# FFN's first rows, the last modulation but one and the third column's end, each put at another place of a fused Mamba, attention and FFN kernel

## The chip, the cores and the metric

The kernel runs on one core of one Trainium2 chip. The metric is device time in microseconds (us) of one execution; before the change it is 2557.99 us, the median of three runs (2556.61 to 2558.02). The core has five engines that run their own instruction streams and meet in semaphores: PE (TensorE, matmuls), DVE (VectorE), ACT (ScalarE), POOL (GpSimd) and SP (SyncE, which only requests DMAs here).

## The reference, cut to what matters

Eight sequences of 512 tokens, 512 wide, in float32. Each is normalised; a state space layer gives `s`, and a block that takes the same normalised input gives `g`:

```
x_attn = rmsnorm(xn);  attn = causal_attention(x_attn)        # 16 heads of 32
mod    = 0.1 * tanh(attn @ A)                                 # 16 wide
h      = rmsnorm(xn)
gate   = silu(h @ W_in.T + (mod * (h @ A)) @ B)               # 2048 wide
up     = h @ W_up.T
ffn    = xn + (gate * up) @ W_down.T
out    = x + s * silu(ffn)
```

Products are made from halves (a high part in a reduced format and the remainder), so one product of the reference is three matmuls here: high by high, high by low, low by high.

## The kernel before, in words

The program has three stages one after the other: the state space layer (up to some 700 us), the attention of all eight sequences (up to some 1480 us), and the FFN. The change touches the last 70 us of attention, in which the first part of the FFN is already mixed in, and the first 30 us of the FFN.

**Attention** works by heads: 16 heads of 8 sequences make 128 heads, four heads are a wave (waves 0 to 31), and each head is three thirds. A list, `steps`, holds for each third what is done in it; `at(third, kind, number)` (line 1315) puts a step there, and every engine walks the same list and does its own share of each step. So a step that is put at another third moves on all engines at once. Third 347, for instance, is the last third of head 115. What belongs to one third, in that order: `weights` (the scores for the exponential, L1680 and L1682 on PE, the exponential L1782 and the cast L1787 on ACT), `largest` for a head six heads later (scores on PE, L1661; the maximum over them on DVE, L1846), `remainder` (L1853 on DVE: the low half of the exponentials), `mixed` (weights by values, L1699 and L1701 on PE), and then single steps. A matmul of `largest` writes one of two PSUM banks, and so waits for DVE's maximum two thirds before it.

The single steps that matter here:

- `modulation` of sequence b: four transposes of AM on PE (L1727), the tanh on ACT (L1810), `modulated` on DVE (L1888), `modulation_out`, two casts on ACT (L1815, L1816), `modulation_low` on DVE (L1893). AM is finished by DVE's sums over a wave (`inverse`, `divided`, `summed`, `gathered`; the last is L1870).
- `largest_in` of wave w: four transposes of the maxima on PE (L1669), a negation on ACT (L1766), then a small DMA that ACT requests (`largest_out`).
- `relaid`: SP's `relay(sp, w, n)` (line 1577) stores the projected Q (n = 0) or K (n = 1) of a wave to a scratch tensor (L1584) and loads it back in another layout (L1593). Behind the last wave's K, `ffn_sync` begins.
- `gate` and `up` of column q (0 to 3): the first columns of the FFN are worked during attention, six matmuls in one third and six in the next (L1712 to L1714), and one more for the modulation's part (L1721). A gate waits for its rows (`m_r[0]`: FH and FL, the two halves of the normalised input of sequence 0, 1 MB each) and for POOL's split of its weight slice (`m_so`, L1919, L1929 and L1932).

Steps that use PSUM banks 0 and 1 in turn (`bank_of`) wait until the step before them on the bank is read.

**The FFN** takes 128 columns. Each is 25 matmuls (`column`, L72 to L74 and L2137), an activation and two products on ACT and DVE (`product`, L2200 to L2232), and 12 matmuls that multiply by the down weights (`down`, L2161 to L2163). `ffn_order()` (line 1987) writes their order out by hand. `slice` splits the weights of one column, on ACT and DVE (L2193, L2219, L2221); column 4 needs slice 4, column 6 slice 6.

Of the kernel before, what the change touches and what calls it, by code (L numbers as in the profile page):

```python
# [24 lines left out]
def f32(ap):  # L25
    return ap.bitcast(F32)
# [6 lines left out]
def build(nc, x, WinT, convw, convb, WxT, Alog, dtb, outWT, Dp, ln1, ln2, WqT, WkT, Wv, Wo, Aw, Bw, WgT, WuT, WdT,  # L33
          ident, umask, arow, maskt, maskT, out):
    ctx = ExitStack()
    with ctx:
# [1275 lines left out]
        thirds, bank_of = {}, {}  # L1312
        EARLY = 4

        def at(third, kind, a, how=None):
            thirds.setdefault(third, []).append((kind, a, how))
# [16 lines left out]
        for b in range(NB):  # L1333
            t = 48 * b - 48

            for k, third in enumerate((-34, -26, -17, -8)):
                if b:
                    at(t + third, "scaled", b, k)
            for d, third, bank in ((0, -3, 0), (1, 0, 1), (2, 1, 0), (3, 3, 1)):
                bank_of["normal", b, d] = bank  # L1340
                if b:
                    at(t + third, "normal", b, d)
                    at(t + third + 1, "normal_low", b, d)
            for r, q, k in ((0, 4, 8), (1, 13, 20), (2, 24, 29), (3, 33, 38)):
                for n, third in ((0, q), (1, k)):
                    bank_of["project", 4 * b + r, n] = n
                    for c in range(4):
                        at(t + third + c, "project", 4 * b + r, (n, c))
                    at(t + third + 4, "project_low", 4 * b + r, n)
                    at(t + third + 5, "relaid", 4 * b + r, n)  # L1350
            for J, third in enumerate((14, 17, 26, 35)):
                bank_of["values", b, J] = 1
                at(t + third, "values", b, J)
                at(t + third + 1, "values_low", b, J)
                at(t + third + 3, "values_end", b, J)
            bank_of["low_rank", b] = 1
            at(t + 45, "low_rank", b)
            at(t + 91, "cleared", b)
            for w, third, bank in ((4 * b, 42, 0), (4 * b + 1, 54, 1), (4 * b + 2, 67, 0), (4 * b + 3, 78, 0)):
                bank_of["largest_in", w] = bank  # L1360
                at(t + third, "largest_in", w)
                at(t + third + 1, "largest_out", w)
                if w + 1 < 4 * NB:
                    at(12 * w + 17, "inverse", w)
                    at(12 * w + 19, "divided", w)
                    at(12 * w + 20, "summed", w)
                    at(12 * w + 21, "gathered", w)
            bank_of["modulation", b] = 0
            if b + 1 < NB:
                at(t + 107, "modulation", b)  # L1370
                at(t + 108, "modulated", b)
                at(t + 109, "modulation_out", b)
                at(t + 110, "modulation_low", b)

        t = 3 * HEADS - 48
        places = [third for third in range(t + 3, t + 48) if third % 12 != 5]
# [200 lines left out]
        def relay(sp, w, n):  # L1577

            r, u = w % 4, w % 2
            sp.wait_ge(a_ql, 2 * w + n + 1)  # L1580
            if w:
                sp.wait_ge(a_qk[n], qk_landed(w - 1))
            for i in range(2):
                sp.dma_start(f32(qk_d[n, r, i]), f32(QT[n][u][i][:, :])).then_inc(a_qo[n], 16)  # L1584
            if w == 1 and n == 0:

                sp.wait_ge(s_so, 16 * NB)
            if w >= 4:
                sp.wait_ge(a_wt, 12 * (w - 4) + 12)
                sp.wait_ge(a_nm, 16 * (w - 3))  # L1590
            sp.wait_ge(a_qo[n], 32 * w + 32)
            for slot in range(3):
                sp.dma_start(f32((QS, KS)[n][32 * slot:32 * slot + 32, 4 * r:4 * r + 4, :]),  # L1593
                             f32(qk_d[n, r, 1 if slot == (1, 2)[n] else 0]).rearrange("(j p) s -> p j s", p=32)).then_inc(a_qk[n], 16)
# [392 lines left out]
        def ffn_order():  # L1987


            yield "slice", 4  # L1990
            yield "sums", 4 * NB - 1
            yield "slice", 5
            yield "rows", 1
            yield "down", 0
            yield "down", 1
            yield "column", 4
            yield "modulation", NB - 1
            yield "product", 4
            yield "slice", 6
            yield "down", 2  # L2000
            yield "down", 3
            for half in range(2):
                for b in range(NB):
                    for f in range(8):
                        q = 64 * half + 8 * b + f
                        if q > EARLY:
                            yield "column", q
                            yield "product", q

                            if (f or b) and q < LAST - 1:  # L2010
                                yield "down", q - 1
                        if f == 0 and b and (half == 0 or b + 1 < NB) or q == 64:
                            yield "rows", 8 * half + b + 1
                        if half == 1 and 1 <= f <= 4 and b > 0:
                            yield "written", 4 * (b - 1) + f - 1
                        if q == EARLY + 1:
                            yield "slice", 7
                        if half == 1 and f == 5:
                            yield "fetched", b
                        if half == 0 and b == NB - 1 and f > 0:  # L2020
                            yield "slice", 7 + f
                if half == 0:
                    yield "down", 63
                    yield "slice", 15
            yield "ended", LAST
            for step in range(5):
                if step < 4:
                    yield "drained", 4 * (NB - 1) + step
                if step:
                    yield "written", 4 * (NB - 1) + step - 1  # L2030
# [32 lines left out]
        def load_rows(sp, n):  # L2063
            rb = n % 2
            sp.dma_start(f32(FH[rb][:, :, :]), f32(rh_d[n % 8])).then_inc(m_r[rb], 16)
            sp.dma_start(f32(FL[rb][:, :, :]), f32(rl_d[n % 8])).then_inc(m_r[rb], 16)

        def ffn_sync(sp):
            sp.wait_ge(a_pj, 8 * NB)
            sp.wait_ge(a_rst, 32 * NB)  # L2070
            load_rows(sp, 0)
            load_slice(sp, 2)

            sp.wait_ge(a_wt, 3 * HEADS - 36)
            sp.wait_ge(a_qo[1], 128 * NB)
            for n in range(EARLY):
                sp.dma_start(DST[:, n, :], wd_[n]).then_inc(m_wd, 16)
            load_slice(sp, 3)
            for kind, n in work:
                if kind == "slice":  # L2080
                    load_slice(sp, n)
                elif kind == "rows":
                    if n == 1:
                        sp.wait_ge(m_do, EARLY)
                        sp.wait_ge(a_pv, HEADS)
                    else:
                        sp.wait_ge(m_u, 8 * (n - 2) + 8)
                    load_rows(sp, n)
                elif kind == "down" and n % 8 == 7:
                    h = n // 8  # L2090
                    if h < NB:
                        for u in range(4):
                            sp.wait_ge(m_fn, 4 * h + u + 1)
                            sp.dma_start(mn_[4 * h + u], M1[u][:, :]).then_inc(m_m[u], 16)
                elif kind == "fetched":
                    for u in range(4):
                        if n == 0:
                            sp.wait_ge(m_m[u], 16 * NB)
                        else:
                            sp.wait_ge(m_t[u], 64 * n)  # L2100
                        sp.dma_start(XT[u][:, :], xn_[4 * n + u]).then_inc(m_t[u], 16)
                        sp.dma_start(ST[u][:, :], sn_[4 * n + u]).then_inc(m_t[u], 16)
                        sp.dma_start(M1[u][:, :], mn_[4 * n + u]).then_inc(m_t[u], 16)
                elif kind == "written":
                    if n < 4 * NB - 4:
                        sp.wait_ge(m_w, 2 * n + 2)
                    elif n < 4 * NB - 1:
                        sp.wait_ge(m_dh, EARLY + n % 4 + 1)
                    else:
                        sp.wait_ge(m_w, 8 * NB - 3)  # L2110
                    sp.dma_start(on_[n], M1[n % 4][:, :]).then_inc(m_t[n % 4], 16)
            for u in range(4):
                sp.wait_ge(m_t[u], 64 * NB)
# [258 lines left out]
```

## Time and profile before

| | us |
|---|---|
| median of three runs | 2557.99 |
| lowest and highest run | 2556.61, 2558.02 |
| the profiled execution | 2558.34 |
| its span, first to last instruction | 2556.0 |
| PE busy in the span | 2479.5 |
| DVE, ACT, POOL busy | 1377.4, 1061.6, 470.5 |

The profiled execution is 0.35 us above the median, and 2.34 us of it lie around the span. Times in the text are counted from the span's start. A row of the time line gives the start, the duration, the engine (SPq is SP's DMA queue), line and operation, output and input, and in brackets the idle time of the engine ahead of it with what ended it. Matmuls overlap, so the distance of two starts says more than a duration.

### The profile page before, as it was taken

The numbers are of one execution on the slowest core, as the hardware profiler recorded it, in microseconds if no ns is written. First come the engines' busy times: TensorE is split into PE (matmuls) and PEld (weight loads), VectorE is DVE, ScalarE is ACT, GpSimd is POOL, SyncE is SP. The second block draws the span as 40 slices with busy tenths as digits, with TensorE's granted clock in tenths as the row PEclk, the third lists the DMA queues.
The fourth block names the chain that finished last, engine by engine and source line by source line (L and its number), as shares of the span: only waits on it lengthen the run. The fifth ranks groups of instructions, "written<-read, shape, count | busy, mean of one in ns | idle before, by whom it ended". The sixth has DMA issues, their size and how long they took to land.

```text
span 2556.0 us, 38395 instructions
## 1 busy us (share of the span) xinstructions
PE 2479.5 (97%) x14359; PEld 1996.6 (78%) x14359; DVE 1377.4 (54%) x2868; ACT 1061.6 (42%) x1764; POOL 470.5 (18%) x416
## 2 busy tenths in 40 slices
PE   6999999999999899999999899999999999999998
PEld 4778878778778677777777678888888788888887
DVE  7767667667556588888888752212123322222223
ACT  5444544544544477777777631111112211111111
POOL 4000000000001244444442610000000202222222
PEclk9999999999999999999999999999999999999999
DMA  4000000100003677666666311111113312222212
GB/s 142 17 22 12 34 17 17 34 17 17 17 17 104 203 211 200 179 190 183 186 160 183 123 58 50 50 50 50 50 50 116 131 42 99 99 95 99 95 66 82
DMA packets 106971, 228.11 MB, mean 89 GB/s; under 512 B 14976, under 2 KB 15488, under 8 KB 100624
## 3 DMA queue, kind: packets, MB, share of 16 engines
q1 hardware_dynamic: 106528, 225.34, 27.8%
q8 instruction: 119, 1.95, 0.3%
q14 instruction: 68, 0.56, 0.1%
q10 hardware_dynamic: 256, 0.26, 0.0%
HBM read 149.77 MB, written 75.50 MB: 88 GB/s over the span
## 4 chain that ended last, share of the span: by engine, by line
PE 87%; DVE 6%; issue 2%; ACT 2%; DMA 2%; SPq 0%; POOL 0%; DVEq 0%; ACTq 0%
PE PS L72 14%; PE PS L74 13%; PE PS L73 13%; PE PS L2161 4%; PE PS L2163 4%; PE PS L2162 4%; PE PS L1661 3%; PE PS L1680 3%; PE PS L1638 2%; PE PS L783 2%; PE PS L782 2%; PE PS L784 2%; PE PS L1640 2%; PE PS L1639 2%; PE PS L768 1%
## 5 line engine op out<-in xcount | busy, mean ns | idle before, releaser
L2230 DVE TENSOR_TENSOR SG<-SG,PS 128x512 f32<-128x512 f32 x124 | 85.3, 688 | 644.9 <-PE PS L74 643.0
L72 PE MATMUL PS<-FH,GU 128*128 128x512 f32 x992 | 387.5, 391 | 1.4 <-DVE DW L2221 1.4
L74 PE MATMUL PS<-FH,GU 128*128 128x512 f32 x992 | 388.3, 391 | 0.0
L73 PE MATMUL PS<-FL,GU 128*128 128x512 f32 x992 | 387.5, 391 | 0.0
L1846 DVE CUSTOM_DVE_ANT_0 PS<-PS,MK 128x512 f32<-128x512 f32 (+3 forms) x512 | 243.6, 504 | 93.2 <-PE PS L1661 92.2
L2200 ACT ACTIVATE SG<-PS 128x512 f32<-128x512 f32 x124 | 74.4, 600 | 466.6 <-PE PS L2137 466.6
L2266 POOL TENSOR_SCALAR XN<-XT,MEAN,RSTD 128x512 f32<-128x512 f32 x32 | 69.7, 2177 | 941.9 <-DMA M<-m_scratch 941.9
L1782 ACT ACTIVATE PF<-PS 128x512 f32<-128x512 f32 (+1 forms) x384 | 200.0, 526 | 85.4 <-PE PS L1682 83.0
L2203 ACT CAST GH<-SG 128x512 fp32r<-128x512 f32 x124 | 76.9, 620 | 352.1 <-DVE SG L2230 352.1
L72 PEld LDWEIGHTS PS<-FH,GU 128*128 128x128 f32 x992 | 186.6, 188 | 42.4 <-issue 1.8
L73 PEld LDWEIGHTS PS<-FL,GU 128*128 128x128 f32 x992 | 186.6, 188 | 41.2
L72 PE MATMUL PS<-XH,WH 128*128 128x512 f32 x512 | 213.1, 416 | 5.4 <-issue 5.4
L74 PEld LDWEIGHTS PS<-FH,GU 128*128 128x128 f32 x992 | 186.7, 188 | 39.8
L74 PE MATMUL PS<-XH,WL 128*128 128x512 f32 x512 | 201.7, 394 | 0.0
L73 PE MATMUL PS<-XL,WH 128*128 128x512 f32 x512 | 200.9, 392 | 0.0
L2161 PE MATMUL PS<-DW,GH 128*128 128x512 f32 x500 | 195.3, 391 | 3.9 <-DVE GL L2232 3.9
L2163 PE MATMUL PS<-DW,GL 128*128 128x512 f32 x500 | 195.2, 390 | 0.0
L2162 PE MATMUL PS<-DW,GH 128*128 128x512 f32 x500 | 195.1, 390 | 0.0
L1661 PE MATMUL PS<-KS,QS 96*128 96x512 f32 (+3 forms) x512 | 169.0, 371 | 14.3 <-DVE MX L1846 11.2
L1853 DVE TENSOR_TENSOR PL<-PF,PH 128x1024 f16<-128x1024 f32 (+1 forms) x128 | 177.8, 1389 | 5.7 <-ACT PH L1787 5.7
L1680 PE MATMUL PS<-QS,KS 97*128 97x512 f32 (+3 forms) x512 | 164.9, 352 | 4.0 <-ACT PF L1782 2.0
L1787 ACT CAST PH<-PF 128x1280 f16<-128x1280 f32 x128 | 161.2, 1260 | 4.0
(294 smaller groups left out, 5321.1 us busy)
## 6 DMA issues: line engine op xcount, KB each, us to landing
qk_scratch<-QT SPq DMA_DIRECT2D x128, 256.0 KB, 4.7
QS<-qk_scratch SPq DMA_DIRECT2D x96, 256.0 KB, 4.1
KS<-qk_scratch SPq DMA_DIRECT2D x96, 256.0 KB, 4.0
FH<-rh_scratch SPq DMA_DIRECT2D x16, 1024.0 KB, 5.4
FL<-rl_scratch SPq DMA_DIRECT2D x16, 1024.0 KB, 7.9
XF<-in_x_dram SPq DMA_DIRECT2D x32, 256.0 KB, 3.8
s_scratch<-ZS SPq DMA_DIRECT2D x8, 1024.0 KB, 4.3
rh_scratch<-RH SPq DMA_DIRECT2D x8, 1024.0 KB, 10.1
```

The lines of the kernel that those rows point to most:

```text
L72: pe.matmul(o, lh(k), xh(k), start=open_ and k == 0, stop=False, skip_group_check=True)
L73: pe.matmul(o, lh(k), xl(k), start=False, stop=False, skip_group_check=True)
L74: last = pe.matmul(o, ll(k), xh(k), start=False, stop=close and k == nk - 1, skip_group_check=True)
L1661: t = pe.matmul(p[:, at:at + n], QS[0:96, h, 128 * k:n], KS[0:96, h, 0:n], start=True, stop=True, skip_group_check=True)
L1680: pe.matmul(p[:, at:at + n], KS[0:97, h, 128 * J:128 * J + 128], QS[0:97, h, 128 * J:512], start=True, stop=False, skip_group_check=True)
L1782: act.activation(PE_[u][:, o:o + at], PS[4 + a % 2][:, 0:at], ACT.Exp, scale=SC).then_inc(a_ex, 1)
L1787: act.copy(PH[u][:, :], PE_[u][:, :]).then_inc(a_ph, 1)
L1846: dve.tensor_tensor_reduce(out=p[:, at:at + n], in0=p[:, at:at + n], in1=MK[:, 512 - n:512], scale=1.0, scalar=NEG, op0=ALU.add, op1=ALU.m ...
L1853: dve.tensor_tensor(PL[u][:, 0:n], PE_[u][:, 0:n], PH[u][:, 0:n], ALU.subtract).then_inc(a_rm, 1)
L2161: pe.matmul(PS[4 + k][:, :], GH[g][:, c], DW[:, f, 0, :], start=f == 0, stop=False, skip_group_check=True)
L2162: pe.matmul(PS[4 + k][:, :], GH[g][:, c], DW[:, f, 1, :], start=False, stop=False, skip_group_check=True)
L2163: t = pe.matmul(PS[4 + k][:, :], GL[g][:, c], DW[:, f, 0, :], start=False, stop=f == 7, skip_group_check=True)
```

## The change

Four places are edited. The load of FH and FL is requested by SP between the stores and the loads of the last wave's K, no longer behind the loads. The modulation of sequence 6 (the last but one) is put at third 353 and on bank 1, before it was at third 347 on bank 0; its other steps follow it. The last `largest_in` (wave 31) goes from third 366 to 367. And `down 2` stands ahead of `column 4`, before it stood behind the modulation of sequence 7.

```diff
-            for w, third, bank in ((4 * b, 42, 0), (4 * b + 1, 54, 1), (4 * b + 2, 67, 0), (4 * b + 3, 78, 0)):
+            for w, third, bank in ((4 * b, 42, 0), (4 * b + 1, 54, 1), (4 * b + 2, 67, 0),
+                                   (4 * b + 3, 78 if b + 1 < NB else 79, 0)):
...
-            bank_of["modulation", b] = 0
+
+            m, bank_of["modulation", b] = (107, 0) if b + 2 < NB else (113, 1)
             if b + 1 < NB:
-                at(t + 107, "modulation", b)
-                at(t + 108, "modulated", b)
-                at(t + 109, "modulation_out", b)
-                at(t + 110, "modulation_low", b)
+                at(t + m, "modulation", b)
+                at(t + m + 1, "modulated", b)
+                at(t + m + 2, "modulation_out", b)
+                at(t + m + 3, "modulation_low", b)
...
             for i in range(2):
                 sp.dma_start(f32(qk_d[n, r, i]), f32(QT[n][u][i][:, :])).then_inc(a_qo[n], 16)
+            if w == 4 * NB - 1 and n == 1:
+
+                sp.wait_ge(a_pj, 8 * NB)
+                sp.wait_ge(a_rst, 32 * NB)
+                load_rows(sp, 0)
...
             yield "down", 0
             yield "down", 1
+            yield "down", 2
             yield "column", 4
             yield "modulation", NB - 1
             yield "product", 4
             yield "slice", 6
-            yield "down", 2
             yield "down", 3
...
         def ffn_sync(sp):
-            sp.wait_ge(a_pj, 8 * NB)
-            sp.wait_ge(a_rst, 32 * NB)
-            load_rows(sp, 0)
             load_slice(sp, 2)
```

On SP, at the K of wave 31 (QT is the projected tile, KS its place in the attention's layout, STGC the staging of a weight slice), before:

```order
L1584 DMA qk_scratch<-QT 128x512 [waits a_k,a_ql]
L1584 DMA qk_scratch<-QT 128x512
L1593 DMA KS<-qk_scratch 32x4x512 [waits a_qo1,a_nm,a_wt]
L1593 DMA KS<-qk_scratch 32x4x512 x2
L2065 DMA FH<-rh_scratch 128x2048 [waits a_rst,a_pj]
L2066 DMA FL<-rl_scratch 128x2048
L2058 DMA STGC<-in_WgT_dram 128x512 [waits m_so]
```

and in the changed kernel:

```order
L1586 DMA qk_scratch<-QT 128x512 [waits a_k,a_ql]
L1586 DMA qk_scratch<-QT 128x512
L2072 DMA FH<-rh_scratch 128x2048 [waits a_rst,a_pj]
L2073 DMA FL<-rl_scratch 128x2048
L1600 DMA KS<-qk_scratch 32x4x512 [waits a_qo1,a_nm,a_wt]
L1600 DMA KS<-qk_scratch 32x4x512 x2
L2065 DMA STGC<-in_WgT_dram 128x512 [waits m_so]
```

The two loads of rows have changed places with the three loads of K and stand ahead of K's wait for its stores.

On PE, from the weights of third 347 to the maxima matmul of third 348, before:

```order
L1680 MATMUL PS<-QS,KS 128x256 [waits a_w,a_nm,a_ex]
L1682 MATMUL PS<-MR,idb 128x128
L1661 MATMUL PS<-KS,QS 128x256 [waits a_k,a_q,a_mx]
L1727 MATMUL PS<-idn,AM 16x128 [waits a_sm,a_ni]
L1727 MATMUL PS<-idn,AM 16x128 x3
L1712 MATMUL PS<-FH,GU 128x512 [waits m_so,m_r0,a_ni]
L1713 MATMUL PS<-FL,GU 128x512
```

and in the changed kernel, there and (behind the line of dots) at third 353:

```order
L1687 MATMUL PS<-QS,KS 128x256 [waits a_w,a_nm,a_ex]
L1689 MATMUL PS<-MR,idb 128x128
L1668 MATMUL PS<-KS,QS 128x256 [waits a_k,a_q,a_mx]
L1719 MATMUL PS<-FH,GU 128x512 [waits m_so,m_r0,a_ni]
L1720 MATMUL PS<-FL,GU 128x512
...
L1734 MATMUL PS<-idn,AM 16x128 [waits a_sm,m_ga]
L1734 MATMUL PS<-idn,AM 16x128 x3
L1687 MATMUL PS<-QS,KS 128x512 [waits a_w,a_nm,a_ex]
L1689 MATMUL PS<-MR,idb 128x128
```

The transposes of AM no longer stand between the maxima of third 347 and the first gate; they stand six thirds later, behind a wait for the first gate's reader (`m_ga`).

On PE, at the end of `down 1`, before:

```order
L2162 MATMUL PS<-DW,GH 128x512
L2163 MATMUL PS<-DW,GL 128x512
L72 MATMUL PS<-FH,GU 128x512 [waits m_so,m_gf]
L73 MATMUL PS<-FL,GU 128x512
L74 MATMUL PS<-FH,GU 128x512
```

and in the changed kernel:

```order
L2166 MATMUL PS<-DW,GH 128x512
L2167 MATMUL PS<-DW,GL 128x512
L2165 MATMUL PS<-DW,GH 128x512 [waits m_do,m_gl]
L2166 MATMUL PS<-DW,GH 128x512
L2167 MATMUL PS<-DW,GL 128x512
```

The twelve matmuls of `down 2` now stand where column 4's wait for its slice (`m_so`) stood, and that wait comes behind them.

## Rows read from the trace of the kernel before

**Rows 1.** PE's waits, 1395 to 1560 us: waited for, us in total, times, longest.

```profile
PE PS L1727 <- DVE AM L1870: 2.3, 1, 2.3
...
PE PS L72 <- DVE DW L2221: 1.4, 1, 1.4
PE PS L1669 <- DVE MX L1846: 1.1, 1, 1.1
PE PS L1712 <- issue: 0.9, 1, 0.9
```

**Rows 2.** Busy us of each engine by stretch, PE clock granted, DMA share, GB/s.

```profile
1408.00:1418.05 10.05, 8.11 (x98) 6.18 (x98) 9.73 (x28) 8.21 (x14) 8.50 (x9) 1.00 0.82 242
1418.05:1422.46 4.41, 1.18 (x5) 0.42 (x5) 3.51 (x8) 2.55 (x5) 4.27 (x5) 0.54 0.99 390
1422.46:1428.66 6.20, 6.20 (x33) 4.60 (x34) 2.17 (x4) 0.60 (x1) 3.76 (x4) 0.50 0.68 245
1428.66:1456.80 28.14, 25.52 (x238) 19.16 (x237) 25.98 (x64) 20.50 (x34) 17.94 (x15) 1.00 0.18 58
```

**Rows 3.** PE's time line, third 347 to third 361.

```profile
1417.83 0.39 PE L1661 MATMUL PS<-KS,QS 96*128 96x256 f32 x1
...
1422.46 0.77 PE L1712 MATMUL PS<-FH,GU 128*128 128x512 f32 x1 [0.91 <-issue]
...
1428.57 0.44 PE L1712 MATMUL PS<-FH,GU 128*128 128x512 f32 x1
...
1436.53 0.49 PE L1661 MATMUL PS<-KS,QS 96*128 96x512 f32 x1
...
1446.02 0.40 PE L1712 MATMUL PS<-FH,GU 128*128 128x512 f32 x1
...
1447.70 0.47 PE L1661 MATMUL PS<-KS,QS 96*128 96x512 f32 x1
...
1449.30 0.40 PE L1712 MATMUL PS<-FH,GU 128*128 128x512 f32 x1
```

**Rows 4.** SP's queue at wave 31's K, and FL's time to landing.

```profile
1405.53 0.84 SPq L1584 DMA_DIRECT2D qk_scratch<-QT  x2
1410.77 1.67 SPq L1593 DMA_DIRECT2D KS<-qk_scratch  x3
...
1412.96 0.43 SPq L2066 DMA_DIRECT2D FL<-rl_scratch  x1
...
DMA to landing us min/median/max: 9.4/9.4/9.4
```

**Rows 5.** POOL's time line: the last piece of slice 0, the first of slice 1.

```profile
1416.80 1.27 POOL L1932 TENSOR_TENSOR GU<-STGC,GU 128x512 fp32r<-128x512 f32 x1
1418.03 2.28 POOL L1919 TENSOR_TENSOR STGC<-STGC,L2C 128x512 f32<-128x512 f32 x1
```

**Rows 6.** DVE's time line, third 347 on.

```profile
1419.34 1.06 DVE L1870 TENSOR_TENSOR AM<-AM 128x64 f32<-128x64 f32 x1
...
1420.79 0.33 DVE L1846 CUSTOM_DVE_ANT_0 PS<-PS,MK 128x128 f32<-128x128 f32 x1
...
1428.52 0.67 DVE L1888 SCALAR_TENSOR_TENSOR TH<-TH,HA 16x512 f32<-16x512 f32 x1
...
1431.77 0.68 DVE L1893 TENSOR_TENSOR MS<-TH,MS 16x512 fp32r<-16x512 f32 x1
...
1448.21 0.70 DVE L1846 CUSTOM_DVE_ANT_0 PS<-PS,MK 128x512 f32<-128x512 f32 x1 [0.49 <-PE PS L1661]
```

**Rows 7.** PE's time line at third 366: weights behind the transposes of wave 31's maxima.

```profile
1457.15 0.42 PE L1680 MATMUL PS<-QS,KS 97*128 97x384 f32 x1
...
1457.64 0.36 PE L1680 MATMUL PS<-QS,KS 97*128 97x256 f32 x1
```

**Rows 8.** DVE's last piece of slice 6, and PE's first matmul of column 6.

```profile
1507.10 0.69 DVE L2221 TENSOR_TENSOR DW<-STGC,DW 128x512 fp32r<-128x512 f32 x1
...
1510.27 0.39 PE L72 MATMUL PS<-FH,GU 128*128 128x512 f32 x1
```

## The prediction

> **What bounds the kernel now.** First the table of the page: PE is busy for 2479.5 of 2556.0 us, so time is lost only where PE stands still or runs slowly. Then PE's waits around the turn from attention to FFN [rows 1]. The reader is to see four waits there that the edits name: the transposes of AM wait 2.3 us for DVE's last sum (L1870), the first gate 0.9 us for something that no engine released ("issue", so a DMA), column 4 (L72) 1.4 us for DVE's split of slice 4, and the transposes of wave 31's maxima 1.1 us for DVE. Then the stretches [rows 2]: up to 1418.05 us PE runs at full clock and is busy 8.11 of 10.05 us; from there to 1422.46 it does next to nothing, the granted clock falls to half, and it stays at 0.50 until 1428.66, while PE is busy without a gap. From there to 1456.80 the clock is 1.00 again, and DVE is busy 25.98 of 28.14 us, so DVE is close to the bound.
>
> **The gap at third 347.** PE's last maxima matmul starts at 1417.83, the first gate at 1422.46 [rows 3]. Two things lie between: AM, and FL, which was requested at 1412.96 and landed 9.4 us later, at 1422.36 [rows 4], the moment the gate began. So moving the modulation alone would gain next to nothing here, and the rows alone only part; the change does both.
>
> *When can the gate start?* The rows are now requested right behind K's stores, at 1405.53 + 0.84 = 1406.4, six us earlier. One bound: FL again takes 9.4 us from its own request at about 1406.8 and lands at 1416.2. The other: the rows' bytes begin only when the stores are through (K's load went out at 1410.77, when they had landed [rows 4]); 2.1 MB at 390 GB/s [rows 2] is 5.4 us, which makes 1416.2 too and leaves 1.9 us for the tail of the landing. The gate also waits for POOL's slice 0, done at 1416.80 + 1.27 = 1418.07 [rows 5]. So it starts at 1418.07 in place of 1422.46: **4.4 us**, as long as POOL is not later.
>
> *The clock.* From the gate's first matmul to the fourth matmul of its second half PE took 1428.57 - 1422.46 = 6.11 us at 0.50. The same instructions of the next column, at full clock, took 1449.30 - 1446.02 = 3.28 us [rows 3]. If the clock does not fall, **2.8 us** more. I take the whole of it: from 1408 to 1418 PE was idle nearly a fifth of the time and the clock held [rows 2], and the gate now fills the longest gap. The least is zero, if it falls all the same.
>
> *What is late next.* At full clock PE comes to the next maxima matmul 1447.70 - 1446.02 = 1.68 us behind the gate's start [rows 3], at 1419.75. That one needs DVE's maximum of two thirds before, which ends at 1420.79 + 0.33 = 1421.1 [rows 6]. PE loses **1.35 us** again, a new wait on DVE. So by third 349 PE is 4.4 + 2.8 - 1.35 = 5.9 us ahead.
>
> **The modulation six thirds later.** No work goes away. PE's four transposes stay; DVE's two operations, 0.67 and 0.68 us long [rows 6], some 1.2 us together as one begins before the other has quite ended, leave a stretch in which DVE idled (busy 2.17 of 6.20 us) and come into the one in which it is nearly the bound [rows 2]. From 1430 on DVE was the one PE waited for, so the 1.2 us are paid there, less DVE's idle 0.49 us at 1448.21 [rows 6]: **-0.8 us**, between 0 and -1.2. The three operations on ACT come into a stretch in which it is busy 20.50 of 28.14 us [rows 2]; I cost them at nothing, ACT's idle time hides them, and without it the tanh and the two casts, put at 0.7 us each like DVE's operations on the same 16 by 512 numbers [rows 6], would cost two us. Bank 1 now serves the first gate, the transposes and the second gate in turn; the tanh that frees it stands three thirds ahead of the second gate. **The first three edits leave 5.9 - 0.8 = 5.1 us.**
>
> **The maxima of wave 31 one third later.** The 1.1 us that PE waited stays, as DVE's last maximum comes no sooner; but the weights of third 367, 1457.64 - 1457.15 = **0.5 us** [rows 7], are now done while it waits. Least 0, most 0.5. The DMA behind it goes out no later and is wanted four thirds on.
>
> **Down 2 ahead of column 4.** Its 12 matmuls, 0.227 us apart, fill 2.7 us, more than the 1.4 us that PE waited for slice 4 [rows 1]; its inputs are several us old. The wait goes. Behind it everything from column 4's end to slice 6 comes 2.7 - 1.4 = 1.3 us later on ACT and DVE: modulation 7, product 4, then slice 6, whose last piece ended at 1507.10 + 0.69 = 1507.8 [rows 8] and would end at 1509.1. Column 6, which needs it, began at 1510.27 [rows 8] and is now reached at 1508.9. So a wait of some 0.2 us comes there; with a late slice 6 up to 1.4. Take **1.2 us**, between 0 and 1.5. Down 3 and column 5 between them need nothing that is late.
>
> **Sum.** 5.1 + 0.5 + 1.2 = 6.8 us. The profiled execution, 2558.3 us, would become 2551.5; it stands 0.35 above the median of 2557.99, which becomes **2551.2 us**. A change below 0.2%, 5.1 us, can hardly be told from none by a measurement of this kernel; the sum is not far above that. The sure ends give 4.4 + 0 - 1.35 - 1.2 = 1.9 us at least and 5.9 + 0.5 + 1.5 = 7.9 at most.
>
> **Rivals.**
>
> *DVE gives back more.* POOL goes on splitting slice 1 from 1418.03 at its old pace. DVE's remainders of thirds 348 and 351, which ran at leisure, now come beside those pieces. The row that tells the price: the small sum of AM took 1.06 us from 1419.34 to 1420.40, while POOL's product ran from 1418.03 to 1420.31 [rows 5, 6]; DVE was let go when POOL ended. Two remainders held up by a POOL piece of 1.27 us [rows 5] each is 2.5 us, and with no idle time to soak it up 6.8 - 2.5 = 4.3 us are left: 2553.7 us. For it speaks DVE's load, against it that DVE would by then wait for PE by some tenths in each third. Chance 0.13. The Trainium skill's page "SBUF — State Buffer", section "Who interferes with whom", says that the port pair which VectorE and GpSimd share is an exclusive lock: of a VectorE instruction with two SBUF inputs and a GpSimd one that reads SBUF, the later one is fully blocked until the other is done. By that rule each collision costs the whole rest of a POOL piece and this rival's price is the right one, rather than the tenths by which a time line seems to stretch; the row of AM agrees (1420.40 against 1420.31).
>
> *The clock falls all the same, or the rows are late.* If the loaded queue delivers the rows only at 1420 or later, or the idle fifth is enough for the clock to fall, the 2.8 us go, and with late rows some two more: 2 to 4 us are left, 2555 us. Against it: both bounds of the landing, and the 1.00 of the stretch up to 1418.05. That the change doesn't do what it says is the end of this case: the gate starts where it did, and 1.7 us are left of the last two edits. Chance 0.11.
>
> *K of wave 31 comes too late, slower.* K's 768 KB now stand behind 2.1 MB of rows. PE wants them at third 354's maxima matmul, 1436.53 before [rows 3], 5.9 us earlier in the forecast: 1430.6. Before, K and the rows together had landed by 1422.36 [rows 4], from a first request at 1410.77; the same bytes in another order, asked for sooner, can hardly be later than that. It would need a landing behind 1437.4 to eat up the 6.8 us, and behind 1442.5 to be slower by over 0.2%; say at 1444, 2559 to 2566 us with the clock falling in the wait. The Trainium skill's page "DMA: Bandwidth & Descriptors", section "Queues, rings and completion order", says that on each DMA engine the descriptors are consumed in ring order, which speaks against this edit: K is served strictly behind the rows. By the rows above that makes K about five us later than now, with eight us left. Chance 0.04.
>
> **How the numbers follow.** The forecast's own case, 5.2 to 7.9 us gained (2550.1 to 2552.8), has 0.72. The range to 2553.9 takes in the DVE case and the clock case with rows in time; below, the runs' scatter of some 0.5 us under the highest sum: 2549.6. Faster by over 0.2% (under 2552.9): 0.72. Within 0.2%: the DVE case and the clock case, 0.13 + 0.11 = 0.24. Slower: 0.04.
>
> **What would show it.** In the profile of the changed kernel FL is requested before 1408 and lands before 1418; PE's first gate starts at 1418 to 1419; the granted clock is 1.00 from 1400 to 1480; no transposes wait 2.3 us for AM; a wait of one to one and a half us for DVE's maximum stands at third 348; the transposes of wave 31 follow the weights of third 367; column 4 has no wait, and column 6 one below half a us. The end of the first weights of wave 31 should lie 5 us earlier. The prediction is wrong if the clock still falls, if the gate waits for POOL or DMA beyond 1419.5, or if PE's waits on DVE from 1430 to 1456 grow by more than 1.5 us.

## The result and the profile after

| | before | changed |
|---|---|---|
| median of the runs, us | 2558.03 (12 runs) | 2553.86 (12 runs) |
| lowest and highest | 2554.92, 2559.64 | 2552.4, 2557.59 |
| the profiled execution, us | 2558.34 | 2553.81 |
| its span | 2556.0 | 2551.7 |

The ratio is 0.9984 (95% interval 0.9976 to 0.9991): 4.1 us less, between 2.3 and 6.1 by the interval. 6.8 us were forecast, 2551.2. The time lies inside the forecast's range by 0.04 us (2553.86 against 2553.9), and as single runs spread from 2552.4 to 2557.59, that it lies inside is luck; the gain stays 1 us short of the 0.2% that the forecast put at 0.72.

PE's waits of the changed kernel, 1395 to 1560 us, in the columns of [rows 1]:

```profile
PE PS L1668 <- DVE MX L1853: 4.2, 6, 1.2
...
PE PS L1719 <- DMA FL<-rl_scratch: 1.3, 1, 1.3
PE PS L1687 <- issue: 0.9, 1, 0.9
PE PS L1676 <- DVE MX L1853: 0.6, 1, 0.6
PE PS L72 <- DVE DW L2225: 0.2, 1, 0.2
```

The wait of 2.3 us for AM is gone. In the place of the 0.9 us in front of the gate stand 1.3 us for FL, and a second wait that no engine ended, 0.9 us in front of the weights of third 348, is new. Wave 31's maxima cost 0.6 in place of 1.1 us, column 6 has the 0.2 us that were forecast, column 4 has none. The wait of one to 1.5 us for DVE's maximum at third 348, which the forecast named as a sign, isn't there.

SP's queue, which answers to [rows 4]:

```profile
1404.88 0.85 SPq L1586 DMA_DIRECT2D qk_scratch<-QT  x2
1405.83 0.42 SPq L2072 DMA_DIRECT2D FH<-rh_scratch  x1
1406.29 1.23 SPq L2073 DMA_DIRECT2D FL<-rl_scratch  x1
1409.96 1.27 SPq L1600 DMA_DIRECT2D KS<-qk_scratch  x3
```

The time from request to landing, of FL, and then of K's three loads:

```profile
DMA to landing us min/median/max: 12.5/12.5/12.5
```

```profile
DMA to landing us min/median/max: 7.7/8.4/10.8
```

FL is requested 6.7 us earlier than before and lands only 3.6 us earlier, at 1418.8, as it took 12.5 us in place of 9.4. The stretches, in the columns of [rows 2]:

```profile
1408.00:1417.19 9.19, 7.55 (x97) 5.80 (x96) 8.90 (x24) 7.35 (x13) 7.63 (x8) 1.00 1.05 330
1417.19:1418.91 1.72, 0.39 (x4) 0.22 (x2) 1.72 (x2) 1.69 (x4) 1.72 (x2) 1.00 0.72 142
1418.91:1422.46 3.55, 2.68 (x25) 1.82 (x26) 2.21 (x8) 0.97 (x2) 3.40 (x4) 1.00 1.01 319
1422.46:1456.80 34.34, 31.52 (x299) 24.19 (x296) 32.13 (x71) 24.27 (x41) 23.04 (x19) 1.00 0.23 78
```

The clock is 1.00 throughout. While FL is waited for, the DMA engines are busy 0.72 of the time, but move 142 GB/s where they moved 390 in [rows 2]. PE's time line, which answers to [rows 3]:

```profile
1417.19 0.38 PE L1668 MATMUL PS<-KS,QS 96*128 96x256 f32 x1
1418.91 0.47 PE L1719 MATMUL PS<-FH,GU 128*128 128x512 f32 x1 [1.33 <-DMA FL<-rl_scratch]
...
1421.39 0.47 PE L1687 MATMUL PS<-QS,KS 97*128 97x512 f32 x1 [0.87 <-issue]
1421.74 0.47 PE L1668 MATMUL PS<-KS,QS 96*128 96x512 f32 x1
...
1424.67 0.48 PE L1668 MATMUL PS<-KS,QS 96*128 96x384 f32 x2
...
1443.44 0.49 PE L1668 MATMUL PS<-KS,QS 96*128 96x512 f32 x1 [0.24 <-DVE MX L1853]
```

The maxima of third 347 stand 0.64 us earlier than before, and so does what lies ahead of the first edit (K's stores at 1404.88 against 1405.53), so all that follows is counted from these maxima. By column 6 the changed kernel is 5.5 us ahead (1504.12 against 1510.27, less 0.64). Of that 1.8 us are lost again 500 us later, in the middle of the FFN, where PE waits for DVE and DVE for weight slice 15. PE's wait there (1980 to 2040 us), of the kernel before and then of the changed one:

```profile
PE PS L2161 <- DVE GL L2232: 3.9, 1, 3.9
```

```profile
PE PS L2165 <- DVE GL L2236: 5.2, 1, 5.2
```

And DVE's in front of it, of the changed kernel, 6.3 us where it was 4.9 before:

```profile
DVE STGC L2223 <- DMA STGC<-in_WdT_dram: 6.3, 1, 6.3
```

No edit touches that place. Two questions follow: why FL is late and what that costs, and whether the two profiled executions stand for their kernels.

### The profile page after: what moved, and what is told of

Same layout as the page of the kernel before. It is cut to its first block, busy times and chain, and to the rows that moved or that the text cites. A ratio compares the mean times of both kernels' runs of the same rounds, so it can differ in the third digit from the quotient of the medians.

```text
span 2551.7 us, 38395 instructions
## 1 busy us (share of the span) xinstructions
PE 2475.5 (97%) x14359; PEld 1994.6 (78%) x14359; DVE 1375.5 (54%) x2868; ACT 1060.3 (42%) x1764; POOL 470.3 (18%) x416
## 4 chain that ended last, share of the span: by engine, by line
PE 86%; DVE 6%; DMA 3%; issue 2%; ACT 2%; SPq 1%; POOL 0%; DVEq 0%; ACTq 0%
PE PS L72 14%; PE PS L74 13%; PE PS L73 13%; PE PS L2165 4%; PE PS L2167 4%; PE PS L2166 4%; PE PS L1668 3%; PE PS L1687 3%; PE PS L783 2%; PE PS L782 2%; PE PS L784 2%; PE PS L1645 2%; PE PS L1647 2%; PE PS L1646 2%; DMA qk_scratch<-QT 2%
```

## The experiments

Twelve kernels were run, each beside the kernel before. Times first; the gain is the ratio's, in us, with its interval.

| run | edit | median, us | ratio (95%) | gain, us |
|---|---|---|---|---|
| e1 | rows early, alone | 2556.62 | 0.9994 (0.9985 to 1.0003) | 1.5 (-0.8 to 3.8) |
| e2 | modulation and maxima, alone | 2558.28 | 1.0002 (0.9993 to 1.0011) | -0.5 (-2.8 to 1.8) |
| e3 | down 2, alone | 2555.03 | 0.9992 (0.9983 to 1.0001) | 2.0 (-0.3 to 4.3) |
| e4 | changed, K behind the rows | 2552.25 | 0.9978 (0.9969 to 0.9988) | 5.6 (3.1 to 7.9) |
| e5 | before, slice 15 early | 2551.57 | 0.9978 (0.9968 to 0.9987) | 5.6 (3.3 to 8.2) |
| e6 | changed, slice 15 early | 2550.11 | 0.9968 (0.9956 to 0.9980) | 8.2 (5.1 to 11.3) |
| e7 | e4 and slice 15 early | 2548.24 | 0.9964 (0.9951 to 0.9978) | 9.2 (5.6 to 12.5) |
| e8 | e4, modulation cut short | 2552.61 | 0.9979 (0.9970 to 0.9988) | 5.4 (3.1 to 7.7) |
| f1 | changed, without down 2 | 2557.23 | 0.9996 (0.9987 to 1.0006) | 1.0 (-1.5 to 3.3) |
| f2 | changed, one K load early | 2553.56 | 0.9980 (0.9971 to 0.9989) | 5.1 (2.8 to 7.4) |
| f3 | changed, without the maxima's move | 2557.58 | 0.9994 (0.9985 to 1.0004) | 1.5 (-1.0 to 3.8) |
| f4 | the maxima's move, alone | 2558.18 | 0.9997 (0.9988 to 1.0006) | 0.8 (-1.5 to 3.1) |

An interval is 4.6 us wide or more, so terms of a us or less are read from the profiles instead. One profile is one execution, and not always a typical one: that of e2 took 3.7 us less than the run's median, those of e4 and f3 4.0 and 5.8 us more. This table is worked out from PE's time line of each run, in us: the start of the first gate and of the maxima of thirds 348 and 349 behind the maxima of third 347; from third 349's maxima to third 360's; from the last maxima of wave 31 to the last weights; from down 0 to column 6; then FL's time to landing, and the time at half clock between 1414 and 1456 us (to 0.4 us, from the stretch's mean clock).

| run | gate | 348 | 349 | 349 to 360 | wave 31 | down 0 to column 6 | FL | half clock |
|---|---|---|---|---|---|---|---|---|
| before | 4.63 | 7.85 | 12.13 | 17.74 | 24.39 | 27.29 | 9.4 | 10.1 |
| e3 | 3.46 | 6.44 | 9.69 | 17.73 | 24.39 | 25.98 | 8.8 | 3.4 |
| e5 | 4.04 | 6.78 | 9.72 | 17.74 | 25.96 | 26.84 | 9.2 | 5.0 |
| f4 | 4.28 | 7.49 | 10.95 | 17.74 | 23.89 | 27.27 | 9.1 | 6.7 |
| e1 | 3.37 | 6.60 | 9.90 | 17.73 | 24.36 | 27.27 | 12.6 | 6.7 |
| e2 | 3.11 | 5.61 | 9.31 | 18.76 | 23.76 | 27.24 | 8.4 | 4.2 |
| changed | 1.72 | 4.55 | 7.48 | 18.77 | 23.79 | 25.98 | 12.5 | 0.0 |
| e6 | 1.91 | 5.13 | 9.12 | 18.76 | 23.77 | 25.98 | 12.7 | 6.7 |
| f1 | 1.39 | 4.06 | 7.00 | 18.77 | 25.31 | 26.86 | 12.2 | 0.0 |
| f3 | 1.76 | 5.98 | 11.30 | 18.75 | 28.66 | 25.99 | 12.5 | 10.1 |
| e4 | 0.39 | 3.41 | 6.37 | 18.77 | 25.31 | 26.01 | 10.1 | 0.0 |
| e7 | 0.23 | 3.28 | 6.24 | 18.79 | 23.76 | 25.99 | 10.2 | 2.5 |
| e8 | 0.23 | 3.29 | 6.24 | 17.81 | 24.52 | 25.98 | 9.8 | 1.7 |
| f2 | 0.55 | 3.41 | 6.37 | 18.76 | 25.27 | 26.02 | 11.3 | 0.0 |

Up to third 349 the first four rows are the same program, and so are the changed kernel, e6, f1 and f3. Where wave 31's column is far from both 23.8 and 24.4, the clock fell there. The last column counts every fall of the clock in its window: in e7 and e8 all of it, and in e5 some 1.5 us of it, lie elsewhere than behind the gap at third 347. The maxima of third 347 themselves, from which all is counted, came at 1417.3 to 1417.8 us in the five kernels with the rows late and at 1417.2 to 1420.4 in the nine with the rows early. These shifts are there before K's stores, ahead of the first edit in time; where they come from was not followed up.

**One part alone.** e1 has only the earlier request of the rows:

```diff
+            if w == 4 * NB - 1 and n == 1:
+                sp.wait_ge(a_pj, 8 * NB)
+                sp.wait_ge(a_rst, 32 * NB)
+                load_rows(sp, 0)
...
-            sp.wait_ge(a_pj, 8 * NB)
-            sp.wait_ge(a_rst, 32 * NB)
-            load_rows(sp, 0)
```

> The first edit alone. Theory (two late things stand in front of the first gate, AM and FL, and each holds it by itself): the gate now starts when the transposes of AM are through, about 0.8 us behind the end of DVE's last sum of AM, so 1 to 1.5 us earlier than before, the clock falls as before, and the time is 0.5 to 1.5 us below the kernel before. Rival (the rows were the whole of the gap): 3 us or more.

e2 has the modulation at third 353 and the maxima at third 367, e3 only down 2:

```diff
...
-            bank_of["modulation", b] = 0
+            m, bank_of["modulation", b] = (107, 0) if b + 2 < NB else (113, 1)
...
```

> The second and third edits without the first and the fourth. Theory: FL, requested as before, still lands at about 1422.4 us, the gate starts there and the clock falls; DVE pays up to 0.8 us for the two operations that it now does where PE waits for it, and 0.5 us come from the maxima of wave 31; the time is within 1 us of the kernel before. Rival (AM was the whole of the gap): 3 us or more below.

```diff
             yield "down", 1
+            yield "down", 2
             yield "column", 4
...
-            yield "down", 2
```

> The fourth edit alone. Theory: column 4's wait of 1.4 us goes, a wait of 0.2 us comes at column 6, 1.2 us below the kernel before. As nothing of this run touches the program before 1470 us or behind 1520 us, its profile also tells what PE's wait in the middle of the FFN (for the product of column 62 or 63, behind slice 15) does from run to run: if the 1.34 us by which that wait was longer in the changed kernel are scatter, its length is different here too, by about a us either way; if they come from the change's first edits, it is 3.9 us as in the kernel before.

The waits of e1, and then of e2, 1395 to 1560 us:

```profile
PE PS L1731 <- DVE AM L1874: 2.3, 1, 2.3
...
PE PS L72 <- DVE DW L2222: 1.4, 1, 1.4
PE PS L1673 <- DVE MX L1850: 1.1, 1, 1.1
```

```profile
PE PS L1712 <- issue: 2.7, 1, 2.7
...
PE PS L1669 <- DVE MX L1846: 0.6, 1, 0.6
```

In e1 PE waits for AM as before and then for nothing, in e2 for the rows alone, and 2.7 us for them (no engine ended that wait; FL landed at 1420.31 and the gate began at 1420.40). Each of the two late things held the gate by itself, and neither edit has a gain that can be told from none. e3's profile has the wait of 0.2 us at column 6 and 1.3 us less from down 0 to column 6, as the changed kernel. PE's wait in the middle of the FFN is 3.8 us in it, which its expectation put down to the change's first edits; f2 and f3, below, speak against that. And e3 was the first to show that the kernel before is not always as its profile was: the same program had its gate 1.2 us sooner, and 3.4 us at half clock in place of 10.1. Its stretches:

```profile
1418.00:1421.00 3.00, 0.67 (x5) 0.32 (x5) 3.00 (x5) 2.01 (x4) 2.94 (x3) 1.00 0.99 397
1421.00:1422.00 1.00, 0.86 (x4) 0.63 (x3) 0.57 (x4) 0.59 (x1) 0.92 (x2) 0.79 1.07 393
1422.00:1425.00 3.00, 3.00 (x11) 1.85 (x10) 0.00 (x0) 0.45 (x1) 2.85 (x4) 0.50 0.88 319
1425.00:1426.00 1.00, 1.00 (x24) 0.92 (x23) 0.91 (x3) 0.15 (x1) 1.00 (x2) 1.00 0.00 0
```

PE stands almost still for three us, the clock falls only when the gate has begun, and it is back at 1425, not at 1428.66 as in [rows 2].

**K's loads and FL.** In e4 K's loads wait until FH and FL have landed, in f2 only the second and third of them do:

```diff
+            if w == 4 * NB - 1 and n == 1:
+                sp.wait_ge(m_r[0], 32)
             sp.wait_ge(a_qo[n], 32 * w + 32)
             for slot in range(3):
```

> The changed kernel, with the three loads of wave 31's K requested only when FH and FL have landed. Theory (the loads of K, requested 3.7 us behind FL and read by 96 partitions' narrow pieces, share the queues with it and hold its last pieces up): FL lands 9 to 10.5 us behind its request in place of 12.5, the first gate starts 1 to 1.4 us earlier, at POOL's end of slice 0, and the small DMA of the negated maxima no longer holds the weights of third 348; K lands before 1423 us and nobody waits for it. What is gained up to third 349 is 0.8 to 1.5 us, since DVE's maximum is what PE then waits for. Rival (FL's landing is set by what was requested ahead of it, K's stores and the rows' own bytes): FL lands at 1418.5 us or later again, and the time is that of the changed kernel, 4 us below the kernel before, or slower by K.

```diff
             for slot in range(3):
+                if w == 4 * NB - 1 and n == 1 and slot == 1:
+                    sp.wait_ge(m_r[0], 32)
```

> The changed kernel where only the second and third of K's three loads wait for the rows' landing. If it is the loads of K in the queues that hold FL up (12.5 us to landing with three of them, 9.8 to 10.2 with none), one gives 10.6 to 11.2 us, and the gate starts 0.2 to 1 us behind the maxima of third 347. If any K load at all costs the whole 2.5 us: 12 us or more.

FL took 12.2 to 12.7 us in all five runs with three K loads behind it (e1 among them), 11.3 with one, and 9.8 to 10.2 in the three with none. e7, below, has e4's edit too; its queue, FL's time to landing, and PE's maxima of third 348:

```profile
1407.54 0.97 SPq L2075 DMA_DIRECT2D FL<-rl_scratch  x1
1417.86 1.27 SPq L1602 DMA_DIRECT2D KS<-qk_scratch  x3
```

```profile
DMA to landing us min/median/max: 10.2/10.2/10.2
```

```profile
1422.36 0.51 PE L1670 MATMUL PS<-KS,QS 96*128 96x512 f32 x1 [1.17 <-DVE MX L1855]
```

FL is there at 1417.7, POOL's slice 0 is done at 1418.63, the gate starts 0.23 us behind the maxima of third 347, and no wait without a releaser is left in front of third 348's weights. What PE waits for is DVE's maximum. So what was requested *behind* FL held it up by some 2.5 us. One K load, requested 3.8 us behind FL, costs 1.1 to 1.5 us by itself (f2). How the rest divides was not tried: e4's edit also holds back the six loads of weights that SP requests behind K, of which the changed kernel requests four before FL lands (from 1417.45 on). Nor was it tried why later loads do so. The new wait of 0.9 us in front of third 348's weights is put down to the small DMA of the negated maxima by elimination: these weights wait for it, ACT requested it 8 us earlier, at 1413.39, and the trace has no landing of it. By the ratios e4 and f2 gain 1 to 1.5 us more than the changed kernel, within the intervals.

**Slice 15.** e5, e6 and e7 request it ahead of the stores of column 63's result:

```diff
                 if kind == "slice":
-                    load_slice(sp, n)
+                    if n != 15:
+                        load_slice(sp, n)
...
                     h = n // 8
+                    if h + 1 == NB:
+                        load_slice(sp, 15)
                     if h < NB:
```

> The kernel before, with slice 15 requested by SP ahead of the stores of column 63's result, no longer behind them. Theory: DVE's 4.9 us of waiting for slice 15 and PE's 3.9 us for DVE go, and with them about 1.7 us of half clock behind the wait: 5 to 6 us below the kernel before. Rival (the engines are held by something else there, so another wait takes its place): less than 2 us. Up to 1480 us this is the kernel before, so its profile is a third sample of the gate's gap and of the half clock behind it: the profile before had the gate 4.6 us behind the maxima of third 347 and 9.9 us at half clock; the run with the last edit alone, the same program up to there, had 3.5 us and 3.3 us. If the first was an outlier, this one has a gap of 3 to 4 us and at most 5 us at half clock.

> The changed kernel with the same move of slice 15. Theory: PE's wait in the middle of the FFN (5.2 us in the profile after, 3.7 to 3.9 in four others) goes with its half clock, 9 to 11 us below the kernel before. It is also a second sample of the changed kernel's turn: FL lands 12 to 12.5 us behind its request again and the first gate starts 1.5 to 2 us behind the maxima of third 347, if K's loads hold FL up in every run; sooner, if that was chance. The clock stays at 1.00 from 1400 to 1480 us.

> The changed kernel with K's loads behind the rows' landing, and slice 15 moved. Theory: the two gains add, 10.5 to 12.5 us below the kernel before, and this is the fastest version. Gate again 0.4 us behind the maxima of third 347.

PE has no wait from 1980 to 2040 us in any of the three, and the clock stays. The first row is the changed kernel, the second e6:

```profile
1998.00:2035.00 37.00, 31.78 (x130) 25.65 (x130) 11.09 (x17) 6.42 (x11) 13.39 (x8) 0.91 0.53 192
```

```profile
1998.00:2035.00 37.00, 37.00 (x164) 30.48 (x163) 13.62 (x21) 8.48 (x15) 13.93 (x8) 1.00 0.46 171
```

So this place costs the kernel before some 5.6 us and is a cost apart from the change's. The gains of e6 (8.2) and e7 (9.2) are below the 9 to 11 and 10.5 to 12.5 that were expected, though their intervals reach there. e7 is the fastest of all that were run. e6 brought the miss that mattered: up to here it is the program of the changed kernel, and its clock is *not* at 1.00:

```profile
1419.00:1420.00 1.00, 0.62 (x5) 0.38 (x3) 1.00 (x3) 1.00 (x3) 1.00 (x2) 0.97 1.02 188
1420.00:1421.00 1.00, 0.00 (x0) 0.00 (x0) 1.00 (x2) 0.97 (x2) 1.00 (x1) 0.50 0.81 125
1421.00:1424.00 3.00, 2.85 (x7) 2.17 (x7) 1.95 (x7) 0.43 (x1) 2.85 (x4) 0.50 1.00 330
```

PE stops at 1419.6 to wait for FL, and the clock goes to 1.2 GHz about as it stops; the gate then runs at that level. f3 had the same, for 10 us; the changed kernel's own profile and f1 did not.

**DVE's price of the modulation.** e8 is e4 with DVE's two operations of sequence 6's modulation on 8 of 512 columns; the rest of that modulation is left out.

```diff
-                    dve.scalar_tensor_tensor(out=TH[:, :], in0=TH[:, :], scalar=0.1, in1=HA[a % 2][:, :],
+                    z = 8 if a == NB - 2 else S
+                    dve.scalar_tensor_tensor(out=TH[:, 0:z], in0=TH[:, 0:z], scalar=0.1, in1=HA[a % 2][:, 0:z],
...
```

> The run with K's loads behind the rows' landing, where DVE's two operations of sequence 6's modulation work on 8 of 512 columns (the rest of that modulation is left out). It measures what the modulation costs DVE at its new place. Theory (1.2 us of DVE work, 0.8 us of PE's time): the first matmul of down 0 stands 0.5 to 1.2 us sooner behind the maxima of third 347 than with whole operations (61.1 us there, of which the clock behind 1456 us took about a us, so the maxima of third 360 are the better mark: 25.1 us there, 24 to 24.6 expected). Rival (DVE gives back more, as POOL's pieces hold its operations up): 2 us or more sooner.

From third 349 to third 360 the eight profiles with the late modulation in full take 18.75 to 18.79 us, the five without 17.73 or 17.74, and e8 17.81 (third 360 at 24.05, as expected). The modulation costs DVE, and so PE, 1.0 us there. At down 0 only 0.2 us of e8's gain are left against e7, since wave 31's stretch takes 24.52 in place of 23.76 us; PE waits 1.1 in place of 0.6 us for wave 31's maxima. How DVE and POOL meet is seen in e8, DVE's row and then POOL's:

```profile
1433.74 1.24 DVE L1898 SCALAR_TENSOR_TENSOR TH<-TH,HA 16x8 f32<-16x8 f32 x1
```

```profile
1432.55 2.41 POOL L1944 TENSOR_TENSOR GU<-STGC,GU 128x512 fp32r<-128x512 f32 x1
```

Eight columns took 1.24 us, until 1434.98, when POOL's product had ended at 1434.96.

**The last two edits.** f1 is the changed kernel without down 2's move, f3 without the maxima's, and f4 has the maxima's move alone:

```diff
-                                   (4 * b + 3, 78 if b + 1 < NB else 79, 0)):
+                                   (4 * b + 3, 78, 0)):
```

> The changed kernel without the fourth edit (down 2 stands behind the modulation of sequence 7 again). A third sample of the changed turn. Theory: FL lands 12.4 to 12.8 us behind its request, the gate starts 1.6 to 2.0 us behind the maxima of third 347, the weights' third 349 is reached 7.4 us behind them if the clock holds and up to 9.2 if it falls to half. Column 4 waits for slice 4 by 1.4 us again and column 6 for nothing; the time is 1.3 us above the changed kernel, 2 to 3.5 us below the kernel before. Rival (the clock never falls in the changed kernel, the one run at half clock was chance): no half clock from 1414 to 1456 us here and in the run without the third edit.

> The changed kernel without the third edit (wave 31's maxima transposed at third 366 as before). The stretch from the last maxima to the last weights before down 0 took 24.36 to 24.39 us in runs without the edit and 23.76 to 23.79 with it, where the clock held: 24.4 expected here, so the edit is worth 0.6 us. If the two edits depend on each other (DVE is later by the modulation), 23.8 or 25. A further sample of the changed turn, as in the run without down 2.

> The third edit alone. The same stretch: 23.8 us in place of 24.4. Up to there it is the kernel before, so it is a fourth sample of that kernel's turn: 349 reached 9.7 us behind the maxima of third 347 with 3 to 5 us at half clock, if the profiled execution before (12.1 and 10) was an outlier. PE's wait in the middle of the FFN is 3.7 to 3.9 us, as in every run so far that has not both the rows early and the modulation late; in this call's other three it is 4.2 us or more, if that is more than chance.

f4's stretch of wave 31 took 23.89 us where 23.8 was expected, against 24.36 to 24.39 without the edit; f3's says nothing, as the clock fell in it for long (28.66). f1's FL took 12.2 us, its gate came at 1.4 and third 349 at 7.0 us, all a little sooner than expected. Its column 4 waits 1.0 us for slice 4, where 1.4 were expected: the clock had fallen in wave 31, PE came later, and from down 0 to column 6 it took 26.86 us, as in e5 (26.84), where the clock fell there too. Its time, 1.0 us below the kernel before, is less of a gain than the 2 to 3.5 expected, within the interval. f3 has 10 us at half clock at the turn, so the rival by which e6 was chance falls. In the middle of the FFN PE waits 3.7 to 4.0 us in the kernel before, e1, e2, e3 and f4, and 5.2, 4.8, 4.2, 4.5, 3.6 and 3.9 in the changed kernel, e4, e8, f1, f2 and f3: the 4.2 or more that f4's expectation asked of f1, f2 and f3 held in f1 alone.

## Why the prediction came out too high, step by step

*Two late things at the gap: right.* e1 and e2 show that each holds the gate alone (3.37 and 3.11 us behind the maxima of third 347, where the kernel before has 3.5 to 4.6).

*When can the gate start: wrong, and the first step that failed.* The prediction took FL's 9.4 us [rows 4] over to a queue in which K's loads come behind FL. There it took 12.5, and PE stood still for it for 1.3 us, though POOL's slice 0 was done at 1417.41: the gate came 1.72 us behind the maxima of third 347. With K out of the way the prediction's own chain holds to a tenth: gate 0.24 us behind the maxima of third 347 forecast, 0.23 in e7 and e8; DVE's maximum at third 348 at 3.27, measured 3.28; third 349 at 12.13 - 5.9 = 6.2, measured 6.24. The prediction had weighed K *against* the rows only in one direction, that K is late. By the Trainium skill's page "DMA: Bandwidth & Descriptors", section "Queues, rings and completion order", it expected K to be served strictly behind the rows. K was later, 7.7 to 10.8 us to landing in place of 3.2 to 5.1, but FL was later too, and K was not strictly behind: two of its three loads landed at 1417.6 and 1418.7, ahead of FL at 1418.8. The same section of the Trainium skill's page says that completion is not first in, first out per issuing engine; that half was not weighed, and these landings agree with it.

*The clock: wrong, and the larger miss.* "I take the whole of it", 2.8 us, from one execution, and that execution had more at half clock than any other of its program: 10.1 us, where e3, e5 and f4 had 3.4 to 6.7. Third 349 stood at 12.13 there and at 9.69, 9.72 and 10.95 in the others, 10.6 in the mean. The changed program had 7.48, 9.12, 7.00 and 11.30, 8.7 in the mean, with the clock down in two of four. So the turn gained 1.9 us in the mean of four and four, where 5.9 were forecast; four samples with such scatter leave that uncertain by more than a us. Of the 4.0 us that are missing, 1.5 are the profile before, slower than the others (12.13 against 10.6), 1.2 are FL with the clock at 1.00 (7.48 against 6.24), and 1.2 the falls of the changed kernel (8.7 against 7.48). The last two hang together: in e4, e7, e8 and f2, whose gates came within 0.6 us, the clock held from the gap to third 361, and third 349 came at 6.2 to 6.4 us. The clock's rival, "falls all the same, or the rows are late", 0.11, with 2 to 4 us left, is in part what happened, both halves of it.

*The modulation on DVE:* 1.0 us, forecast 0.8, between 0 and 1.2. *The rival that DVE gives back more*, 2.5 us, is wrong in size: 1.0 in every profile. Its mechanism is there; the rule of the Trainium skill's page "SBUF — State Buffer", section "Who interferes with whom", that the later of the two is blocked until the other is done, agrees with e8's rows (1434.98 against 1434.96).

*The maxima of wave 31:* 0.5 to 0.6 us, forecast 0.5. *Down 2:* 1.3 us, forecast 1.2, with the forecast wait of 0.2 at column 6; 0.9 by f1 and e5, where a fall of the clock in wave 31 had already taken part of column 4's wait. *K of wave 31 too late:* nobody waited for it.

*The sum* by these measurements is 1.9 - 1.0 + 0.6 + 1.3 = 2.8 us, inside the measured 2.3 to 6.1; the forecast's 6.8 is outside. The two profiles alone would have given 5.5 at column 6. The 1.3 us between 2.8 and the measured 4.1 are not explained; they are less than the interval. With slice 15 early in both kernels the change is worth 2.6 us (e6's 8.2 less e5's 5.6), near the sum, but both have wide intervals.

*The middle of the FFN* was not in the prediction. Of the 1.34 us by which PE waited longer there, at most a part is the change's: the waits of both groups overlap. Five of the six profiles with rows early and modulation late have 6.7 us at half clock from 1998 to 2035 us and one 3.7, all five others 3.7. Whether that is chance stays open, and so does whether the change pays something there.

## What to carry to other kernels

A term that rests on a fall of the clock is taken from several executions of the same program, or carried as a range: the same gap was followed by 3 to 10 us at half clock. A landing time belongs to the queue that it was read in, with what stands ahead of the transfer *and* what follows within its time; a load that is urgent can be kept from company by letting the next request wait for it. And a wait that an edit doesn't touch, such as slice 15's, may be worth more than the edit.

## What the runs showed of the hardware

FL, 1 MB, landed some 2.5 us later when three loads of 256 KB to 32 partitions each were requested 3.7 us after it and weight loads behind them (12.2 to 12.7 against 9.8 to 10.2 us), and 1.1 to 1.5 later with one such load alone (f2). While K was on its way the DMA engines of the changed kernel moved 166 GB/s though they were busy throughout (1414 to 1417.4 us, before the weight loads were requested), and those of e6 125 to 188 (1419 to 1421), where [rows 2] has up to 390. The clock went to half in all six profiles in which the gate came 3.1 to 4.6 us behind the maxima, in two of the four with 1.4 to 1.9 us, and in none of the four with 0.2 to 0.6 (two of these had a fall ahead of the gap, at 1412 to 1416 us). A DVE operation on 16 by 8 numbers took as long as POOL's running product had left (e8, 1.24 us, to 1434.98 and 1434.96).
